# A decoder layer on eight cores: first inputs in packed transfers, more filling products, w1's sums later

## The chip, the cores and the metric

The kernel runs on all 8 cores of one Trainium2 chip, one program for all. Core c works on one half (128 tokens) of one of four sequences, together with the 128 tokens before it, which the recurrence needs. No core talks to another. The metric is the device time in microseconds of the slowest core.

## What is computed

One decoder layer on x of 4 x 256 tokens x 256 features. Cut to what matters:

```
# state-space part, DI = 512, N = 16, K = 4
hs, gate = split(x @ Win.T)                       # 512 + 512 channels
hs  = silu(causal_conv(hs, Wconv, K taps) + bconv)
dt_in, B, C = split(hs @ Wx.T)                    # 128 + 16 + 16
dt  = softplus(dt_in @ Wdt.T + bdt)
h_t = exp(-exp(A_log) * dt) * h_{t-1} + dt * B_t * hs    # for each channel and each of 16 states
y   = (sum_n C_t,n h_t,n + D * hs) * silu(gate)
x   = layernorm(x + y @ Wout.T)
# attention weights from ctx alone, applied to x
x   = layernorm(x + x @ softmax(q(ctx) k(ctx).T).T)
# feed-forward with ternary weights (mean of |W|) and 8-bit activations
x   = layernorm(x + bitlinear(silu(bitlinear(x, W1)), W2))
```

## The kernel before

Channels lie on the 128 partitions, in four chunks of 128 channels (DC = 4); tokens run along the free dimension (T = 256: 128 earlier ones and the core's own M = 128). Every engine has an instruction stream written out by hand; they meet at semaphores.

The front, up to the first scan, is what the change touches. SyncE issues the input transfers in a fixed order (L278 to L290): xT, vec (all small vectors), chunk 3 of win, ident, chunks 1 and 2 of win, wx, wbc, wdt, w1, wing, ctxT, wqk. ScalarE issues chunk 0 of win (L743). Each has its own semaphore.

TensorE runs warm_up (L313, WARM_UP products of ones into an unused bank), then proj for chunks 0, 3, 1, 2 (L319, line L325), then for i from 0 to 3 dt_input(i) and bc_input(i) (L337, L348), which sum the products of hs with wx and wbc over the chunks in the order 0, 1, 3, 2. Each waits for the next chunk of hs. Then come dt_proj(0) (L389), bc_transpose, dt_proj(1), the transposes of u and the inputs of the scan (L450). A float32 product is two instructions in the trace.

ScalarE waits for vec, computes exp(A_log) (L745), loads the table for silu (L746), and then runs first_tap(0), read_proj3, silu(0), first_tap(1), first_tap(2), silu(1), silu(3), silu(2). first_tap (L624) scales a projection by the last conv tap and adds the bias. The three earlier taps of chunks 0, 1 and 2 are on VectorE (earlier_taps, L915); those of chunk 3 are on GpSimd (taps3, L815), from a copy that read_proj3 makes.

VectorE runs constants, a copy of ident to bf16, earlier_taps for chunks 0, 1, 2, then abs_w1(0) and abs_w1(1) (L965: sums of |w1| over a quarter of it; the first waits for w1's transfer), read_xdt (L935, dtin), read_bc (L946), read_bcT (L950), dt_times_hs(0) (u), the first B diagonals (L956) and uT, and then the 32 scans (L1016), one for each pair of states of each chunk, with other work put at numbered slots between them. The other two sums of w1 are at slots 2 and 4. Once read_bc is done, SyncE stores C and B and reads them back broadcast to all partitions (L293 to L302), and then loads w2, wnat and woutT.

Of the kernel before, what the change touches and what calls it, by code (L numbers as in the profile page):

```python
# [95 lines left out]

WARM_UP = 3
FILL = {"acc": 14, "up": 13}

def decoder_layer(nc, xT_d, win_d, vec_d, ident_d, wx_d, wing_d, wbc_d, wdt_d, ctxT_d, wqk_d, wnat_d, woutT_d,
                  w1_d, w2_d, c_d, b_d, out_d):
    with ExitStack() as ctx:
# [3 lines left out]
        def sem(name):  # L107
# [3 lines left out]
        xT = sb("xT", [P, HK, T])  # L111
        win = sb("win", [P, DC, HK, P])
        vec = sb("vec", [P, V_ALL])
        ident = sb("ident", [P, P])
        wx = sb("wx", [P, DC, R])
        wing = sb("wing", [P, HK, DI])
        wbc = sb("wbc", [P, DC, BC_ROWS])
        wdt = sb("wdt", [P, DI])
        ctxT = sb("ctxT", [P, H])
        wqk = sb("wqk", [P, 2, P])  # L120
        wnat = sb("wnat", [P, HK, P])
# [80 lines left out]
        y_out = sb("y_out", [P, H])  # L202

        banks = [ctx.enter_context(nc.psum_tensor(f"bank{i}", [P, 512], F32)) for i in range(8)]

        ld = {n: sem("ld_" + n) for n in
              ["xT", "vec", "ident", "wx", "wing", "wbc", "wdt", "ctxT", "wqk", "wnat", "woutT", "woutT3", "w1", "w2"]
              + [f"win{c}" for c in range(DC)]}
        bank_full = [sem(f"bank{i}_full") for i in range(8)]
# [64 lines left out]
        def _(sp):  # L274
# [15 lines left out]
            load("wqk", wqk[:, :, :], wqk_d)  # L290

# [20 lines left out]
        def _(pe):  # L312
            def warm_up():  # L313

                pe.wait_ge(ones_ready, 1)
                for _ in range(WARM_UP):
                    nc.tensor.matmul(bank("bc")[:, 0:P], ones[:, 0:P], ones[:, 0:P], start=True, stop=True)

            def proj(c):  # L319
                name = f"proj{c}"  # L320
                if c == 0:
                    pe.wait_ge(ld["xT"], 16)
                pe.wait_ge(ld[f"win{c}"], 16)
                for k in range(HK):
                    mm = nc.tensor.matmul(bank(name)[:, 0:T], win[:, c, k, :], xT[:, k, :], start=(k == 0),  # L325
                                          stop=(k == HK - 1))
                mm.then_inc(full(name), 1)
# [9 lines left out]
            def dt_input(i):  # L337

                if i == 0:
                    pe.wait_ge(ld["wx"], 16)  # L340
                    wait_free(pe, "xdt")
                pe.wait_ge(hs_ready, i + 1)
                mm = nc.tensor.matmul(bank("xdt")[:, 0:T], wx[:, ORDER[i], :], hs[:, ORDER[i], :], start=(i == 0),  # L343
                                      stop=(i == DC - 1))
                if i == DC - 1:
                    mm.then_inc(full("xdt"), 1)

            def bc_input(i):  # L348

                if i == 0:  # L350
                    pe.wait_ge(ld["wbc"], 16)
                mm = nc.tensor.matmul(bank("bc")[0:BC_ROWS, 0:T], wbc[:, ORDER[i], :], hs[:, ORDER[i], :],
                                      start=(i == 0), stop=(i == DC - 1))
                if i == DC - 1:
                    mm.then_inc(full("bc"), 1)
# [256 lines left out]
        def _(act):  # L612
# [182 lines left out]
        def _(pool):  # L795
# [7 lines left out]
            def constants():  # L803
                nc.gpsimd.memset(mhalf[:, :], -0.5)
                nc.gpsimd.memset(phalf[:, :], 0.5)
                nc.gpsimd.memset(nround[:, :], -ROUND)
                nc.gpsimd.memset(decay[:, :, :, 0:1], 0.0).then_inc(tiles_ready, 1)
                link(nc.gpsimd.memset(bc_mask[:, :], 1.0))
                pool.wait_ge(ld["vec"], 16)
                nc.gpsimd.tensor_scalar(bc_mask[:, 0:M], bc_mask[:, 0:M], vec[0:BC_ROWS, V_PREFIX:V_PREFIX + 1], 1.0,  # L810
                                        ALU.mult, ALU.mult).then_inc(mask_ready, 1)
# [86 lines left out]
        def _(dve):  # L898
# [298 lines left out]
```

## Time and profile before

| | us |
|---|---|
| median of 3 runs | 88.27 (88.0 to 88.37) |
| profiled execution | 87.84 |
| its span, slowest core (core 2) | 86.0 |
| outside the span | 1.84 |
| spans of the eight cores | 84.5 to 86.0 |

Busy in the span of core 2: TensorE 69.0 us (80%), VectorE 64.0 (74%), ScalarE 60.2 (70%), GpSimd 43.0 (50%). In the 40 equal slices of 2.15 us VectorE is at 90% or more from the 12th to the 32nd; in the first nine no engine is busy throughout. Times in rows are counted from the start of the core's span. A timeline row gives start, duration, engine, line, operation, output and inputs, shapes and count; in square brackets stands how long the engine was idle before and what ended that. "PE" is TensorE's products, "DVE" VectorE, "ACT" ScalarE, "POOL" GpSimd, and "SPq" SyncE's queue of instructions.

### The profile page before, as it was taken

Reading aid. Unit: us, or ns where it says so; the run is one execution under the profiler, and the core shown is the slowest. Engines: PE = TensorE matmul, PEld = TensorE weight load, DVE = VectorE, ACT = ScalarE, POOL = GpSimd, SP = SyncE. Lnnn points to the kernel's source line nnn. Section 1 sums busy time; section 2 is a strip of 40 time slices with the busy share of each in tenths; the row PEclk is TensorE's granted clock in tenths of the full one; section 3 lists DMA queues with packets and bytes.
Section 4 is the critical chain, followed back from the end, with each engine's and each line's share of the span. In section 5 each row is a group of like instructions: output and inputs, shape, how many; then the busy total and the mean of one; then the engine's idle time right before and its main releaser. Section 6 shows DMA issues by size and latency. Waiting matters only on the chain.

```text
span 86.0 us, 1158 instructions; the slowest of 8 cores (84.5 to 86.0 us)
## 1 busy us (share of the span) xinstructions
PE 69.0 (80%) x348; PEld 50.1 (58%) x349; DVE 64.0 (74%) x109; ACT 60.2 (70%) x127; POOL 43.0 (50%) x65
## 2 busy tenths in 40 slices
PE   4369869786999976929999999999998869698700
PEld 4155723334876755819888899687886644143400
DVE  1013393856896999999999999999999729749360
ACT  4164757179999978999949999999996066153200
POOL 2010895006999974363778365998689004000020
PEclk9999999999999999999999999999999999999975
DMA  0778998101899970000000000000000000000001
GB/s 15 239 109 234 297 327 282 59 5 30 84 380 294 355 270 0 0 4 0 0 0 0 4 0 8 0 0 0 0 0 0 0 0 0 0 0 0 0 0 61
DMA packets 3209, 6.57 MB, mean 76 GB/s; under 512 B 498, under 2 KB 1924, under 8 KB 2948
## 3 DMA queue, kind: packets, MB, share of 16 engines
q1 hardware_dynamic: 3060, 6.38, 25.0%
q10 hardware_dynamic: 144, 0.13, 0.5%
q8 instruction: 2, 0.03, 0.2%
q14 instruction: 3, 0.02, 0.1%
HBM read 6.37 MB, written 0.14 MB: 76 GB/s over the span
## 4 chain that ended last, share of the span: by engine, by line
PE 23%; issue 22%; POOL 16%; DVE 14%; DMA 12%; ACT 5%; SPq 4%; POOLq 1%; ACTq 0%
POOL hc L866 12%; DMA w1f<-in_w 12%; PE bank L450 10%; SPq L276 4%; DVE h L1016 4%; PE bank L470 3%; POOL ub L854 2%; PE bank L333 2%; PE bank L389 2%; DVE u L974 2%; ACT L757 1%; POOL diag_B L840 1%; ACT decay L713 1%; PE bank L508 1%; PE bank L424 1%
## 5 line engine op out<-in xcount | busy, mean ns | idle before, releaser
L1016 DVE TENSOR_TENSOR_SCAN h<-decay,bank 128x512 f32<-128x512 f32 x28 | 32.6, 1203 | 2.0 <-PE bank L450 1.9
L866 POOL TENSOR_TENSOR hc<-h,Cb 128x256 f32<-128x256 f32 x31 | 24.3, 795 | 11.5 <-DVE h L1016 11.5
L450 PE MATMUL bank<-diag_B,uT 128*128 128x256 f32 x112 | 29.1, 384 | 1.1 <-DVE uT L978 0.5
L713 ACT ACTIVATE decay<-dt,negA 128x255 f32<-128x255 f32 x64 | 28.1, 499 | 0.0
L450 PEld LDWEIGHTS bank<-diag_B,uT 128*128 128x128 f32 x112 | 19.4, 190 | 4.2 <-POOL diag_B L840 1.0
L470 PE MATMUL bank<-ident,hc 128*128 128x128 f32 x64 | 12.1, 276 | 0.7 <-POOL hc L866 0.5
L470 PEld LDWEIGHTS bank<-ident,hc 128*128 128x128 f32 x64 | 8.3, 141 | 4.0 <-POOL hc L866 1.7
L840 POOL TENSOR_TENSOR diag_B<-ident,Bt 128x512 f32<-128x512 f32 x6 | 6.0, 1042 | 6.0 <-DVE diag_B L956 6.0
L325 PE MATMUL bank<-xT,win 128*128 128x256 f32 x16 | 5.4, 495 | 2.8 <-DMA win<-in_win 2.8
L325 PEld LDWEIGHTS bank<-xT,win 128*128 128x128 f32 x16 | 3.9, 256 | 4.2 <-DMA xT<-in_xT 2.5
L479 PE MATMUL bank<-w1q,identb 128*128 128x512 bf16 x26 | 5.9, 379 | 0.1
L1016 DVE TENSOR_TENSOR_SCAN h<-decay,ub 128x512 f32<-128x512 f32 x4 | 5.8, 1450 | 0.0
L915 DVE SCALAR_TENSOR_TENSOR conv<-bank,vec,conv 128x255 f32<-128x255 f32 (+2 forms) x9 | 4.2, 480 | 1.6 <-ACT conv L624 1.4
L854 POOL TENSOR_TENSOR ub<-u,Bb 128x512 f32<-128x512 f32 x4 | 5.1, 1278 | 0.0
L479 PEld LDWEIGHTS bank<-w1q,identb 128*128 128x128 bf16 x27 | 2.6, 98 | 3.1
L719 ACT ACTIVATE zT<-bank 128x128 f32<-128x128 f32 x4 | 1.1, 272 | 4.7 <-PE bank L499 4.7
L881 POOL TENSOR_TENSOR rstd<-vareps,mhalf 128x1 f32<-128x1 f32 x2 | 1.1, 554 | 5.3 <-DVE vareps L1099 5.3
L968 DVE TENSOR_REDUCE wsum<-w1f 128x1 f32<-128x512 f32 x4 | 2.6, 670 | 1.5 <-DMA w1f<-in_w 1.5
L909 DVE TENSOR_SCALAR negA<-negA 128x64 f32<-128x64 f32 x1 | 0.3, 292 | 4.3 <-ACT negA L745 4.3
L343 PE MATMUL bank<-hs,wx 128*128 128x256 f32 x8 | 2.7, 418 | 0.8 <-ACT hs L633 0.8
L871 POOL TENSOR_TENSOR std<-vareps,phalf 128x1 f32<-128x1 f32 x1 | 0.6, 566 | 5.5 <-DVE vareps L1048 5.5
L652 ACT ACTIVATE dt<-bank,vec 128x256 f32<-128x256 f32 x4 | 1.7, 471 | 2.2 <-PE bank L389 2.2
(135 smaller groups left out, 107.2 us busy)
## 6 DMA issues: line engine op xcount, KB each, us to landing
w1f<-in_w SPq DMA_DIRECT2D x1, 1024.0 KB, 10.2
w2f<-in_w SPq DMA_DIRECT2D x1, 1024.0 KB, 10.8
Cb<-c_rows SPq DMA_DIRECT2D x1, 768.0 KB, 7.5
wing<-in_wing SPq DMA_DIRECT2D x1, 512.0 KB, 11.0
win<-in_win SPq DMA_DIRECT2D x3, 128.0 KB, 6.2
woutT<-in_woutT SPq DMA_DIRECT2D x1, 384.0 KB, 9.8
xT<-in_xT SPq DMA_DIRECT2D x1, 256.0 KB, 4.0
wx<-in_wx SPq DMA_DIRECT2D x1, 256.0 KB, 6.6
```

Source lines behind the costliest of these rows:

```text
L276: sp.dma_start(dst, src).then_inc(ld[name], 16)
L325: mm = nc.tensor.matmul(bank(name)[:, 0:T], win[:, c, k, :], xT[:, k, :], start=(k == 0), stop=(k == HK - 1))
L343: mm = nc.tensor.matmul(bank("xdt")[:, 0:T], wx[:, ORDER[i], :], hs[:, ORDER[i], :], start=(i == 0), stop=(i == DC - 1))
L450: mm = nc.tensor.matmul(inputs(step).rearrange("p (j t) -> p j t", j=2)[:, :, half * M:(half + 1) * M], uT[:, c, half, :], diag_B[:, half, ...
L470: mm = nc.tensor.matmul(bank(f"y{c}")[:, 0:P], hc[:, step % HC_RING, j, :], ident[:, :], is_transpose=True, start=False, stop=(n + j == N ...
L479: nc.tensor.matmul(bank("q2T1"), identb[:, :], w1q[:, 0, 0:512], start=True, stop=True)
L713: a = nc.scalar.activation(decay[:, step % DECAY_RING, j, 1:T], dt[:, c, 1:T], ACT.Exp, scale=negA[:, i:i + 1])
L840: nc.gpsimd.tensor_tensor(diag_B[:, :, n, :], ident[:, :].unsqueeze(1).unsqueeze(1).to_broadcast([P, 2, 2, P]), Bt[:, :, n].unsqueeze(3).t ...
L854: nc.gpsimd.tensor_tensor(ub[:, turn % 2, :, :], u[:, c, :].unsqueeze(1).to_broadcast([P, 2, T]), Bb[:, POOL_PAIRS.index(n // 2), :, :], A ...
L866: nc.gpsimd.tensor_tensor(hc[:, step % HC_RING, :, :], h[:, step % H_RING, :, M:T], Cb[:, n:n + 2, :], ALU.mult).then_inc(hc_ready, 1)
L915: return nc.vector.scalar_tensor_tensor(out=conv[:, c, j:T], in0=bank(f"proj{c}")[:, 0:T - j], scalar=vec[:, V_CONV + c * K + K - 1 - j:V_ ...
L1016: nc.vector.tensor_tensor_scan(h[:, step % H_RING, :, :].rearrange("p j t -> p (j t)"), decay[:, step % DECAY_RING, :, :].rearrange("p j t ...
```

## The change

Seven things, all in the front:

- Inputs are laid side by side in memory and loaded together: win's chunk 0 with vec (one transfer, on ScalarE's queue), chunks 3 and 1, chunk 2 with ident, wx with wdt and wbc, ctxT with wqk. In place of 13 input transfers on SyncE and one on ScalarE before C and B are stored there are 7 and one. Rows of win's chunks are no longer pieces of 1 KB out of 4 KB.
- The waits follow: all that waited for vec waits for win0_vec, for ident for win2_ident; the first hs product waits for w_xbcdt, and the waits for wbc and wdt are gone.
- WARM_UP is 7 and not 3.
- stay_warm(i) puts 0, 5, 3 and 0 products of ones ahead of dt_input(0) to dt_input(3), into the bank of dt1, ahead of the wait for hs.
- On ScalarE first_tap(1) goes ahead of silu(0).
- On VectorE the copy of ident goes behind the conv taps.
- The first two sums of w1 move from ahead of read_xdt: one behind read_bc, one behind the second B diagonals.

```diff
-WARM_UP = 3
+WARM_UP = 7
+WAIT_FILL = (0, 5, 3, 0)
...
             load("xT", xT[:, :, :], xT_d)
-            load("vec", vec[:, :], vec_d)
-            load("win3", win[:, 3, :, :], win_d[:, 3, :, :])
-            load("ident", ident[:, :], ident_d)
-            load("win1", win[:, 1, :, :], win_d[:, 1, :, :])
-            load("win2", win[:, 2, :, :], win_d[:, 2, :, :])
-            load("wx", wx[:, :, :], wx_d)
-            load("wbc", wbc[:, :, :], wbc_d)
-            load("wdt", wdt[:, :], wdt_d)
+            load("win31", win31[:, :], win31_d)
+            load("win2_ident", win2_ident[:, :], win2_ident_d)
+            load("w_xbcdt", w_xbcdt[:, :], w_xbcdt_d)
             load("w1", w1f[:, :], w1_d)
             load("wing", wing[:, :, :], wing_d)
-            load("ctxT", ctxT[:, :], ctxT_d)
-            load("wqk", wqk[:, :, :], wqk_d)
+            load("ctx_wqk", ctx_wqk[:, :], ctx_wqk_d)
...
+            def stay_warm(i):
+
+                for _ in range(WAIT_FILL[i]):
+                    nc.tensor.matmul(bank("dt1")[:, 0:P], ones[:, 0:P], ones[:, 0:P], start=True, stop=True)
...
             def dt_input(i):
 
                 if i == 0:
-                    pe.wait_ge(ld["wx"], 16)
+                    pe.wait_ge(ld["w_xbcdt"], 16)
                     wait_free(pe, "xdt")
                 pe.wait_ge(hs_ready, i + 1)
...
             for i in range(DC):
+                stay_warm(i)
                 dt_input(i)
                 bc_input(i)
...
-            nc.scalar.dma_start(win[:, 0, :, :], win_d[:, 0, :, :]).then_inc(ld["win0"], 16)
-            act.wait_ge(ld["vec"], 16)
+            nc.scalar.dma_start(win0_vec[:, :], win0_vec_d).then_inc(ld["win0_vec"], 16)
+            act.wait_ge(ld["win0_vec"], 16)
...
             read_proj3()
+            first_tap(1)
             silu(0)
-            first_tap(1)
             first_tap(2)
...
             constants()
-            dve.wait_ge(ld["ident"], 16)
-            nc.vector.tensor_copy(identb[:, :], ident[:, :])
             earlier_taps(0)
             earlier_taps(1)
             earlier_taps(2)
-            abs_w1(0)
-            abs_w1(1)
+            dve.wait_ge(ld["win2_ident"], 16)
+            nc.vector.tensor_copy(identb[:, :], ident[:, :])
             read_xdt()
             read_bc()
+            abs_w1(0)
             read_bcT()
             dt_times_hs(0)
             first_B_diagonals(0)
             read_uT0()
             first_B_diagonals(1)
+            abs_w1(1)
```

## Rows read from the trace of the kernel before

**Rows 1.** Timeline of DVE, core 2 and core 5: first scans, core 5's dtin.
```profile
core 2 of [0, 1, 2, 3, 4, 5, 6, 7], span 86.0 us
20.84 1.22 DVE L1016 TENSOR_TENSOR_SCAN h<-decay,bank 128x512 f32<-128x512 f32 x1 [0.83 <-PE bank L450]
...
core 5 of [0, 1, 2, 3, 4, 5, 6, 7], span 84.5 us
19.34 1.22 DVE L1016 TENSOR_TENSOR_SCAN h<-decay,bank 128x512 f32<-128x512 f32 x1 [0.83 <-PE bank L450]
...
14.88 0.42 DVE L935 COPY dtin<-bank 128x256 f32<-128x256 f32 x1
```

**Rows 2.** Chain that ended last, core 2, from 0 to 21 us.
```profile
4.94 10.23 DMA w1f<-in_w
...
16.39 0.42 DVE dtin L935
```

**Rows 3.** Timeline of DVE, core 2, from 15 to 21 us.
```profile
15.19 1.28 DVE L968 TENSOR_REDUCE wsum<-w1f 128x1 f32<-128x512 f32 x2 [1.48 <-DMA w1f<-in_w]
...
16.71 0.41 DVE L946 TENSOR_TENSOR bc<-bank,bc_mask 48x256 f32<-48x256 f32 x1
17.91 0.19 DVE L950 COPY Bt<-bank 128x32 f32<-128x32 f32 x1 [0.79 <-PE bank L361]
...
19.53 0.47 DVE L956 TENSOR_SCALAR diag_B<-ident,Bt 128x128 f32<-128x128 f32 x2
```

**Rows 4.** Timeline of PE, core 2, from 0 to 16 us.
```profile
1.18 1.65 PE L317 MATMUL bank<-ones 128*128 128x128 f32 x6 [1.18 <-DVE ones L907]
...
5.04 3.37 PE L325 MATMUL bank<-xT,win 128*128 128x256 f32 x8 [2.21 <-DMA win<-in_win]
...
9.01 1.99 PE L325 MATMUL bank<-xT,win 128*128 128x256 f32 x8 [0.60 <-DMA win<-in_win]
...
10.84 0.59 PE L343 MATMUL bank<-hs,wx 128*128 128x256 f32 x2
...
12.79 0.70 PE L343 MATMUL bank<-hs,wx 128*128 128x256 f32 x2 [0.80 <-ACT hs L633]
...
15.17 0.70 PE L343 MATMUL bank<-hs,wx 128*128 128x256 f32 x2
```

**Rows 5.** Timeline of PE, core 0, from 0 to 16 us.
```profile
4.68 6.56 PE L325 MATMUL bank<-xT,win 128*128 128x256 f32 x16 [1.85 <-DMA win<-in_win]
```

**Rows 6.** Timeline of ACT, DVE and POOL, core 2, from 5 to 13 us.
```profile
5.38 1.28 ACT L746 ACT_TABLE_LOAD   x1
...
7.12 0.56 ACT L624 ACTIVATE conv<-bank,vec 128x256 f32<-128x256 f32 x1 [0.46 <-PE bank L325]
...
9.43 0.42 ACT L633 ACTIVATE hs<-conv 128x256 f32<-128x256 f32 x1 [0.15 <-DVE conv L915]
...
10.40 2.32 POOL L823 TENSOR_TENSOR conv<-conv,tap 128x255 f32<-128x255 f32 x3
...
10.77 2.94 DVE L915 SCALAR_TENSOR_TENSOR conv<-bank,vec,conv 128x255 f32<-128x255 f32 x6 [1.37 <-ACT conv L624]
```

**Rows 7.** Timeline of PE at 67 us, and its groups by shape (mean ns).
```profile
67.50 0.61 PE L493 MATMUL bank<-ident,vT 128*128 128x128 f32 x4
...
L493 PE MATMUL bank<-ident,vT 128*128 128x128 f32 x4 | 0.6, 275 | 0.0
```

**Rows 8.** wdt: issue, landings (cores 2, 5); stretches (last: clock, DMA share, GB/s).
```profile
4.46 0.43 SPq L276 DMA_DIRECT2D wdt<-in_wdt  x1
...
wdt<-in_wdt SPq DMA_DIRECT2D x1, 256.0 KB, 7.5
...
DMA to landing us min/median/max: 5.9/5.9/5.9
...
4.00:7.00 3.00, 1.96 (x5) 1.63 (x6) 0.29 (x1) 1.54 (x2) 0.37 (x1) 1.00 0.69 114
7.00:12.00 5.00, 4.39 (x17) 2.81 (x15) 2.74 (x7) 2.94 (x6) 2.85 (x5) 1.00 0.99 297
```

More of the change, by code:

```diff
@@ L111, in decoder_layer @@
         xT = sb("xT", [P, HK, T])
[L112 to L115, printed above, removed]
+        win0_vec = sb("win0_vec", [P, H + V_ALL])
+        win31 = sb("win31", [P, 2 * H])
+        win2_ident = sb("win2_ident", [P, H + P])
+        w_xbcdt = sb("w_xbcdt", [P, 2 * DI + DC * BC_ROWS])
         wing = sb("wing", [P, HK, DI])
[L117 to L120, printed above, removed]
+        ctx_wqk = sb("ctx_wqk", [P, 2 * H])
         wnat = sb("wnat", [P, HK, P])
@@ L202, in decoder_layer @@
         y_out = sb("y_out", [P, H])
+        vec = win0_vec[:, H:H + V_ALL]
+        ident = win2_ident[:, H:H + P]
+        win = {0: win0_vec[:, 0:H], 3: win31[:, 0:H], 1: win31[:, H:2 * H], 2: win2_ident[:, 0:H]}
+        win_load = {0: "win0_vec", 3: "win31", 1: "win31", 2: "win2_ident"}
+        wx, wdt = w_xbcdt[:, 0:DI], w_xbcdt[:, DI:2 * DI]
+        wbc = w_xbcdt[:, 2 * DI:2 * DI + DC * BC_ROWS]
         banks = [ctx.enter_context(nc.psum_tensor(f"bank{i}", [P, 512], F32)) for i in range(8)]
         ld = {n: sem("ld_" + n) for n in
-              ["xT", "vec", "ident", "wx", "wing", "wbc", "wdt", "ctxT", "wqk", "wnat", "woutT", "woutT3", "w1", "w2"]
-              + [f"win{c}" for c in range(DC)]}
+              ["xT", "win0_vec", "win31", "win2_ident", "w_xbcdt", "wing", "ctx_wqk", "wnat", "woutT", "woutT3", "w1", "w2"]}
         bank_full = [sem(f"bank{i}_full") for i in range(8)]
@@ L322, in proj @@
                     pe.wait_ge(ld["xT"], 16)
-                pe.wait_ge(ld[f"win{c}"], 16)
+                pe.wait_ge(ld[win_load[c]], 16)
                 for k in range(HK):
-                    mm = nc.tensor.matmul(bank(name)[:, 0:T], win[:, c, k, :], xT[:, k, :], start=(k == 0),
+                    mm = nc.tensor.matmul(bank(name)[:, 0:T], win[c][:, k * P:(k + 1) * P], xT[:, k, :], start=(k == 0),
                                           stop=(k == HK - 1))
@@ L339, in dt_input @@
                 if i == 0:
-                    pe.wait_ge(ld["wx"], 16)
+                    pe.wait_ge(ld["w_xbcdt"], 16)
                     wait_free(pe, "xdt")
                 pe.wait_ge(hs_ready, i + 1)
-                mm = nc.tensor.matmul(bank("xdt")[:, 0:T], wx[:, ORDER[i], :], hs[:, ORDER[i], :], start=(i == 0),
+                mm = nc.tensor.matmul(bank("xdt")[:, 0:T], wx[:, ORDER[i] * R:(ORDER[i] + 1) * R], hs[:, ORDER[i], :], start=(i == 0),
                                       stop=(i == DC - 1))
@@ L348, in bc_input @@
             def bc_input(i):
-                if i == 0:
-                    pe.wait_ge(ld["wbc"], 16)
-                mm = nc.tensor.matmul(bank("bc")[0:BC_ROWS, 0:T], wbc[:, ORDER[i], :], hs[:, ORDER[i], :],
+                mm = nc.tensor.matmul(bank("bc")[0:BC_ROWS, 0:T], wbc[:, ORDER[i] * BC_ROWS:(ORDER[i] + 1) * BC_ROWS], hs[:, ORDER[i], :],
                                       start=(i == 0), stop=(i == DC - 1))
@@ L385, in dt_proj @@
                 if part == 0:
-                    pe.wait_ge(ld["wdt"], 16)
                     wait_read(pe, "xdt")
@@ L808, in constants @@
                 link(nc.gpsimd.memset(bc_mask[:, :], 1.0))
-                pool.wait_ge(ld["vec"], 16)
+                pool.wait_ge(ld["win0_vec"], 16)
                 nc.gpsimd.tensor_scalar(bc_mask[:, 0:M], bc_mask[:, 0:M], vec[0:BC_ROWS, V_PREFIX:V_PREFIX + 1], 1.0,
@@ L828, in skip_diagonals @@
             def skip_diagonals():
-                pool.wait_ge(ld["ident"], 16)
+                pool.wait_ge(ld["win2_ident"], 16)
                 for c in range(DC):
@@ L1165 @@
     wxT = get("L0_attn_Wx").T
+    flat = lambda a: a.reshape(P, -1)
+    beside = lambda *a: np.ascontiguousarray(np.concatenate(a, 1))
+    win = winT[:, :DI].reshape(HK, P, DC, P).transpose(2, 1, 0, 3).reshape(DC, P, H)
+    wbc = rows(np.concatenate([wxT[:, R + N:], np.zeros((DI, B_ROW - N), wxT.dtype), wxT[:, R:R + N]], 1))
     shared = {
-        "win": np.ascontiguousarray(winT[:, :DI].reshape(HK, P, DC, P).transpose(1, 2, 0, 3)),
-        "ident": np.eye(P, dtype=np.float32), "wx": rows(wxT[:, :R]), "wing": rows(winT[:, DI:]),
-        "wbc": rows(np.concatenate([wxT[:, R + N:], np.zeros((DI, B_ROW - N), wxT.dtype), wxT[:, R:R + N]], 1)), "wdt": np.ascontiguousarray(get("L0_attn_Wdt").T),
-        "wqk": np.ascontiguousarray(np.stack([get("L0_xattn_Wq").T, get("L0_xattn_Wk").T], 1)),
+        "win31": beside(win[3], win[1]), "win2_ident": beside(win[2], np.eye(P, dtype=np.float32)),
+        "w_xbcdt": beside(flat(rows(wxT[:, :R])), get("L0_attn_Wdt").T, flat(wbc)), "wing": rows(winT[:, DI:]),
         "wnat": rows(np.ascontiguousarray(get("L0_attn_Wout")[:, DI - P:])), "woutT": rows(get("L0_attn_Wout").T),
@@ L1184 @@
         tokens = np.concatenate([before, x[b, half * M:(half + 1) * M]], 0)
-        cores.append({"xT": rows(tokens.T), "vec": np.ascontiguousarray(vec),
-                      "ctxT": np.ascontiguousarray(ctx[b].T), **shared})
-    order = ["xT", "win", "vec", "ident", "wx", "wing", "wbc", "wdt", "ctxT", "wqk", "wnat", "woutT", "w1", "w2"]
+        cores.append({"xT": rows(tokens.T), "win0_vec": beside(win[0], vec),
+                      "ctx_wqk": beside(ctx[b].T, get("L0_xattn_Wq").T, get("L0_xattn_Wk").T), **shared})
+    order = ["xT", "win0_vec", "win31", "win2_ident", "w_xbcdt", "wing", "ctx_wqk", "wnat", "woutT", "w1", "w2"]
     nc = bacc.Bacc("TRN2", target_bir_lowering=False, num_devices=1)
```

7 lines of the change are left out of this document (3 added, 4 removed).

## The prediction

> **What bounds the kernel now.** I read the spans of the cores first, then for each core the start of its first scan, then the chain of waits of the slowest core up to that scan, and only then the single engines. The first scan (DVE, L1016) starts at 20.84 us on core 2, whose span is 86.0, and at 19.34 on core 5, whose span is 84.5 [rows 1]. These are the latest and the earliest of eight cores, and what follows the first scan is 65.2 us on both. So the part behind the first scan is the same whatever came before it, the front counts one for one, and the question is only what this change does to the first 20.84 us of the slowest core.
>
> The chain through that front [rows 2] runs over w1's transfer (issued at 4.94, landed 10.23 us later), two sums of w1 on DVE, and then the copy of dtin at 16.39. From that copy to the first scan is 20.84 - 16.39 = 4.45 us, and core 5 has 19.34 - 14.88 = 4.46 [rows 1]: also a constant. I call the start of that copy D. The whole case is where D goes. On core 2 DVE idled 1.48 us for w1 and summed for 1.28 [rows 3], while TensorE's last product for xdt began with the pair at 15.17 and was over at 15.17 + 0.70 = 15.87 [rows 4]. Without the sums D would be 15.87 and not 16.39: w1 costs 0.52 us on this core, and TensorE stands right behind it.
>
> Behind TensorE stands the conv chain. Product pairs for hs follow each other every 1.19 us (12.79 to 15.17 for two of the four chunks), after 0.80 us of waiting for the second hs [rows 4]. On core 0 sixteen of them took 6.56 us, 0.41 each, so it stayed at the lower level for nearly all its projections [rows 5].
>
> **The change part by part.** *w1's sums.* They leave the place ahead of dtin: 0.52 us on core 2. Both are still paid by DVE. The first goes between bc's copy and Bt's. DVE is idle there from 16.71 + 0.41 = 17.12 to 17.91, 0.79 us [rows 3], for a sum of 0.64 (half of 1.28), so it is nearly hidden; with its own latency I put 0.05 to 0.1 us on the chain. If w1 has not landed by then (15.17 now), Bt, u and everything behind it wait. The second goes behind the diagonals, which end at 19.53 + 0.47 = 20.00, ahead of the scan at 20.84: 0.84 of idle for 0.64, hidden.
>
> *Warm-up.* Three products (six instructions, 1.65 us from 1.18 [rows 4]) become seven, fourteen instructions: 1.65 + 8 x 0.21 = 3.4 us, to about 4.6, when the data come at 5.04 anyway. Nothing waits for them. TensorE now works almost unbroken from 1.18, not from 5.04, 3.9 us earlier. On core 2 its rate rose about 3 us after unbroken work began, on core 0 at the earliest some 5 us after 4.68 [rows 4, 5]. From 1.18 this gives a rise between 4.2 and 7. Within that range the first projection is done 1.1 us (warm) or 2.08 us (cold, 5.04 to ACT's tap at 7.12 [rows 4, 6]) after its start.
>
> *What this frees is limited by ACT.* The table load that its taps need ends at 5.38 + 1.28 = 6.66 [rows 6], and it hangs on vec, which is now part of the first chunk's transfer and lands with it, about where both land now. So the first tap moves from 7.12 to 6.7 at best, and stays near 7.1 where the clock is late.
>
> *hs.* From the tap at 6.7: DVE's three taps end at about 8.7 and are followed at once by the next chunk's, which now start at 10.77 [rows 6]. first_tap(1) now runs ahead of silu(0), behind read_proj3, at about 8.1 to 8.7, just in time if win31 has landed by 6. The first hs is ready at about 9.2 (now 9.43 + 0.42 = 9.85 [rows 6]). If the clock is late, proj3 and proj1 are ready later, first_tap(1) ends at about 9.6, and since silu(0) is now queued behind it the first hs is ready at about 10.05. The second hs comes 1.5 us after the first (three taps of 0.49), the third from POOL, whose additions end at 10.40 + 2.32 = 12.72 now, 5.6 us after the first tap's start [rows 6]; they would end at 11.5 to 12.7, and the hs behind them comes at 12.0 to 13.2.
>
> *Fills.* Five and three products of 128x128 stand ahead of the second and the third hs products. In the queue they run before the wait for hs, so they are not free where hs is already there. Four such instructions take 0.61 us, of which 0.275 is the last one's own [rows 7], so 0.11 each; five products are ten instructions, 1.1 us, and three are 0.66. From the first hs product on, D is then 3 x 1.19 + 0.70 + 1.1 + 0.66 = 6.03 us later; today it is 15.87 - 10.84 = 5.03 [rows 4]. The second hs comes 0.3 us after the first pair ends, the third before it is wanted, so some 1.4 us of the fills is pure cost. What the early projections gain, the fills largely eat.
>
> *Transfers.* Thirteen issues on SP before C become seven, of 0.43 us each with gaps; wdt's bytes are issued at 2.1 instead of 4.46 [rows 8]. The order of the bytes is the same. dt_input(0) waited for wx alone; it now waits for wx, wbc and wdt together. wdt's bytes landed at 4.46 + 7.5 = 12.0 on core 2 and at 4.45 + 5.9 = 10.35 on core 5 [rows 8]. If nothing about the rate changed, the first hs product would start there. But core 2 moved only 114 GB/s from 4 to 7 us with its DMA engines 0.69 busy, and 297 GB/s from 7 to 12 [rows 8]. Rows of 380, 512 and 1024 B become rows of 1.4 to 4.9 KB, about half the packets for the same bytes. If half of the lost time goes, (297 - 114)/297 x 3 us / 2 = 0.9 us, it lands at 11.1 on core 2; if all of it, 10.2 and 9.2 with the earlier issue. The unknown is bounded at 9 and 12. I take 10 or less, near the first hs, because both the low stretch and the late issue are attacked at once; this is the weakest step.
>
> What does the Trainium skill say? "DMA: Bandwidth & Descriptors", section Bandwidth, holds that transfers under 64 KB are descriptor-dominated and gives 138 GB/s at 64 KB against 341 at 1 MB: by that the 47.5 and 64 KB transfers of vec and ident cost more than their bytes, and folding them in brings the later ones forward by, as an estimate from that page, under 1 us. The trace agrees in direction only: the slow stretch from 4 to 7 us is where these small transfers run, and their separate cost no row shows. The sum does not use it.
>
> **The sum.** With loads in time, D is the first hs product plus 6.03: 9.22 + 6.03 = 15.25 on a core with an early clock, 10.07 + 6.03 = 16.1 on one with a late clock. With 0.07 for w1's sum in the chain these are 15.3 and 16.2. The slowest of eight cores is nearer the second, and I take 15.8. Against 16.39 that is 0.6 less: the profiled execution of 87.84 (span 86.0 and 1.84 around it) becomes 87.25. The median of the runs is 88.27, 0.43 above the profiled one; on it 0.6 less is 87.7.
>
> **The rivals.** *Slower: the packed w_xbcdt lands after the first hs.* Then D is its landing plus 6.03 and all 1.76 us of fill is added to it. It decides from a landing of 10.3 on the slowest core on (16.39 - 0.07 - 6.03). At 11.1, D is 17.2, 0.8 more: 89.1; at 12.0 it is 1.7 more, 90.0. For it speaks wdt's landing now, 10.35 to 12.0, and that the slowest core decides; against it the earlier issue and the slow stretch that longer rows may shorten. The Trainium skill, same page, section "Why a DMA increments its semaphore by 16 and not by 1", says that only the full 16 means that all data landed: no part of a packed transfer can be used earlier. By that rule the wait is for wdt's bytes though wx's are enough; no run here shows a transfer used in part.
>
> *No change.* The slowest core has a late clock and win31 late (its first use needs both chunks now), the first hs comes at 10.3 to 10.5, D is 16.3 to 16.5: 88.2 to 88.4. For it speaks that core 0 spent nearly all its projections at the lower rate [rows 5].
>
> *Faster than forecast.* All cores are warm by 5 and the loads are quick: D is 15.3 on all, 1.1 less: 87.2. If in addition the fills cost less than 0.11 each it goes to 86.9.
>
> **How the numbers follow.** Forecast (D of 15.5 to 16.2) 0.50, of which 0.1 falls within 0.5%; faster than that 0.08; no change 0.14; late w_xbcdt 0.28. About 0.5%, 0.44 us, is what a measurement of this kernel can tell from no change. So faster 0.48, within 0.24, slower 0.28. The range takes in the first three cases and the late landing up to 11.1: 86.9 to 89.1. The likeliest case alone is 87.3 to 88.1.
>
> **What would show it.** Right: the first scan on the slowest core at about 20.3; span minus first scan still 65.2; no wait for w1 ahead of dtin; the first L325 group at 0.25 per instruction on some cores; dtin waiting for TensorE; the second and third hs products starting right behind fills with no idle time. Wrong: an idle TensorE ahead of the first hs product that ends with w_xbcdt; a Bt copy that waits for w1; a remainder other than 65.2; or hs products waiting behind the fills for ACT, which would mean that the fills are free and D comes earlier than I say.

## The result

The changed kernel takes 89.22 us (88.6 to 89.51, 4 runs) where the kernel before, run beside it, takes 88.13 (87.79 to 88.37). Its ratio is 1.012, with a 95% interval of 1.007 to 1.017. It is 1.1 us slower; I had forecast 0.6 faster and a range that ended at 89.1. The profiled execution took 89.51 us, with a span of 87.7. In some executions the cores of one die show a lower granted clock and the time is some per cent longer; the ratios and their intervals leave such executions out, the medians do not, so where the two disagree the ratio counts.

The spans of the cores, from the profile of the changed kernel:

```profile
core 0: 87.0 us, clock 0.987
core 1: 84.7 us, clock 0.991
core 2: 85.0 us, clock 0.988
core 3: 85.5 us, clock 0.984
core 4: 84.5 us, clock 0.985
core 5: 85.2 us, clock 0.988
core 6: 87.7 us, clock 0.973
core 7: 85.8 us, clock 0.997
```

Six cores are at 84.5 to 85.8, about where the eight were before (84.5 to 86.0). Two are far behind, and the slowest is the time. What answers to [rows 1] is on core 6 and core 1 the first scan and, ahead of it, the copy of dtin; the timeline of VectorE of both (here and below, rows that a reading does not need are left out between those shown):

```profile
core 6 of [0, 1, 2, 3, 4, 5, 6, 7], span 87.7 us
18.02 0.42 DVE L935 COPY dtin<-bank 128x256 f32<-128x256 f32 x1 [3.39 <-PE bank L346]
18.93 0.67 DVE L968 TENSOR_REDUCE wsum<-w1f 128x1 f32<-128x512 f32 x1
22.42 1.22 DVE L1016 TENSOR_TENSOR_SCAN h<-decay,bank 128x512 f32<-128x512 f32 x1 [0.24 <-PE bank L449]
...
core 1 of [0, 1, 2, 3, 4, 5, 6, 7], span 84.7 us
15.09 0.42 DVE L935 COPY dtin<-bank 128x256 f32<-128x256 f32 x1 [3.71 <-PE bank L346]
19.48 1.22 DVE L1016 TENSOR_TENSOR_SCAN h<-decay,bank 128x512 f32<-128x512 f32 x1 [0.24 <-PE bank L449]
```

Span less first scan is 65.3 and 65.2 us, as before, and so it is on five of the other six cores; core 4 has 64.2. From dtin to the first scan it is 4.40 and 4.39, against 4.45: the two sums of w1 are behind dtin now and cost nothing there. DVE no longer waits for w1 but 3.4 to 3.7 us for TensorE. All of the loss is ahead of dtin, where TensorE's timeline answers to [rows 4] and [rows 5]. Core 6, the slowest, then core 0, then core 1, one of the quick ones:

```profile
core 6 of [0, 1, 2, 3, 4, 5, 6, 7], span 87.7 us
1.17 3.36 PE L315 MATMUL bank<-ones 128*128 128x128 f32 x14 [1.17 <-DVE ones L907]
6.62 1.10 PE L328 MATMUL bank<-xT,win_vec 128*128 128x256 f32 x4 [2.09 <-DMA win_vec<-in_win_vec]
7.56 3.35 PE L328 MATMUL bank<-xT,win 128*128 128x256 f32 x8
10.70 1.30 PE L328 MATMUL bank<-xT,win_ident 128*128 128x256 f32 x4
11.95 0.67 PE L346 MATMUL bank<-hs,w_xbcdt 128*128 128x256 f32 x2
13.12 1.38 PE L320 MATMUL bank<-ones 128*128 128x128 f32 x10
14.34 0.60 PE L346 MATMUL bank<-hs,w_xbcdt 128*128 128x256 f32 x2
15.43 0.94 PE L320 MATMUL bank<-ones 128*128 128x128 f32 x6
16.20 0.60 PE L346 MATMUL bank<-hs,w_xbcdt 128*128 128x256 f32 x2
17.29 0.70 PE L346 MATMUL bank<-hs,w_xbcdt 128*128 128x256 f32 x2
...
core 0 of [0, 1, 2, 3, 4, 5, 6, 7], span 87.0 us
5.32 2.05 PE L328 MATMUL bank<-xT,win_vec 128*128 128x256 f32 x4 [0.79 <-DMA win_vec<-in_win_vec]
7.16 3.07 PE L328 MATMUL bank<-xT,win 128*128 128x256 f32 x8
10.07 1.03 PE L328 MATMUL bank<-xT,win_ident 128*128 128x256 f32 x4
11.28 0.67 PE L346 MATMUL bank<-hs,w_xbcdt 128*128 128x256 f32 x2 [0.19 <-ACT hs L633]
...
core 1 of [0, 1, 2, 3, 4, 5, 6, 7], span 84.7 us
4.83 1.10 PE L328 MATMUL bank<-xT,win_vec 128*128 128x256 f32 x4 [0.30 <-DMA win_vec<-in_win_vec]
5.77 1.89 PE L328 MATMUL bank<-xT,win 128*128 128x256 f32 x8
8.99 0.69 PE L346 MATMUL bank<-hs,w_xbcdt 128*128 128x256 f32 x2 [0.47 <-DMA w_xbcdt<-in_w_xbcdt]
```

Two things are to be seen. First, the fills (L320) follow each hs product at once and the next hs product follows the fills without idle time: hs was there. From the first hs product to dtin it is 18.02 - 11.95 = 6.07 us on core 6 and 15.09 - 8.99 = 6.10 on core 1, against 5.55 on the slowest core before (16.39 - 10.84 [rows 2, 4]), of which w1 was 0.52. Second, the first hs product itself is at 9.0 on core 1 and at 11.3 and 12.0 on cores 0 and 6. Core 6 got its first data at 6.5 us, 1.6 later than any core of the profiled execution before, after 2.09 us without work. It had the higher clock (four instructions in 1.10) and lost it: eight instructions then take 3.35 us where core 1 takes 1.89. The stretches of core 6, with the granted clock as the third number from the end:

```profile
4.50:7.80 3.30, 1.21 (x7) 1.08 (x7) 0.28 (x1) 1.28 (x2) 0.37 (x1) 1.00 0.90 268
7.80:11.20 3.40, 3.40 (x10) 2.69 (x9) 1.45 (x3) 1.93 (x5) 1.42 (x4) 0.51 0.96 304
```

The packed transfers themselves were as quick as hoped. From 4 to 7 us core 6 moved 235 GB/s, where core 2 before had 114 [rows 8]; over the eight cores it is 171 to 261 against 98 to 184; w_xbcdt landed at 8.9 to 10.1 us on the eight cores, w1 at 12.3 to 13.5 (before 13.5 to 15.2).

### The profile page after: what moved, and what is told of

Its sections match the earlier page's. It is cut to its first block, busy times and chain, and to the rows that moved or that the text cites. A ratio compares the mean times of both kernels' runs of the same rounds, so it can differ in the third digit from the quotient of the medians.

```text
span 87.7 us, 1199 instructions; the slowest of 8 cores (84.5 to 87.7 us)
## 1 busy us (share of the span) xinstructions
PE 72.6 (83%) x372; PEld 53.8 (61%) x373; DVE 64.0 (73%) x109; ACT 60.1 (68%) x127; POOL 43.0 (49%) x65
## 4 chain that ended last, share of the span: by engine, by line
PE 36%; issue 20%; POOL 16%; DVE 12%; DMA 7%; ACT 5%; POOLq 1%; ACTq 0%
POOL hc L866 12%; PE bank L449 10%; DMA win_vec<-in_win_vec 7%; PE bank L328 6%; DVE h L1016 4%; PE bank L469 3%; PE bank L353 3%; PE bank L320 2%; PE bank L346 2%; POOL ub L854 2%; PE bank L336 2%; PE bank L388 2%; DVE u L974 2%; ACT L757 1%; POOL diag_B L840 1%
## 5 line engine op out<-in xcount | busy, mean ns | idle before, releaser
L866 POOL TENSOR_TENSOR hc<-h,Cb 128x256 f32<-128x256 f32 x31 | 24.3, 795 | 11.5 <-DVE h L1016 11.5
L469 PE MATMUL bank<-win_ident,hc 128*128 128x128 f32 x64 | 12.1, 276 | 0.7 <-POOL hc L866 0.5
L469 PEld LDWEIGHTS bank<-win_ident,hc 128*128 128x128 f32 x64 | 8.3, 141 | 4.0 <-POOL hc L866 1.6
L840 POOL TENSOR_TENSOR diag_B<-win_ident,Bt 128x512 f32<-128x512 f32 x6 | 6.0, 1043 | 6.8 <-DVE diag_B L956 6.8
L915 DVE SCALAR_TENSOR_TENSOR conv<-bank,win_vec,conv 128x255 f32<-128x255 f32 (+2 forms) x9 | 4.2, 481 | 3.2 <-ACT conv L624 2.9
L315 PE MATMUL bank<-ones 128*128 128x128 f32 x14 | 3.4, 433 | 1.2 <-DVE ones L907 1.2
L315 PEld LDWEIGHTS bank<-ones 128*128 128x128 f32 x14 | 3.1, 331 | 1.2 <-DVE ones L907 1.2
L652 ACT ACTIVATE dt<-bank,win_vec 128x256 f32<-128x256 f32 x4 | 1.7, 471 | 3.0 <-PE bank L388 3.0
L328 PE MATMUL bank<-xT,win 128*128 128x256 f32 x8 | 3.3, 594 | 0.0
## 6 DMA issues: line engine op xcount, KB each, us to landing
w1f<-in_w SPq DMA_DIRECT2D x1, 1024.0 KB, 10.8
w2f<-in_w SPq DMA_DIRECT2D x1, 1024.0 KB, 10.4
woutT<-in_woutT SPq DMA_DIRECT2D x1, 384.0 KB, 10.4
```

The source lines that it names most:

```text
L328: mm = nc.tensor.matmul(bank(name)[:, 0:T], win[c][:, k * P:(k + 1) * P], xT[:, k, :], start=(k == 0), stop=(k == HK - 1))
L469: mm = nc.tensor.matmul(bank(f"y{c}")[:, 0:P], hc[:, step % HC_RING, j, :], ident[:, :], is_transpose=True, start=False, stop=(n + j == N ...
L840: nc.gpsimd.tensor_tensor(diag_B[:, :, n, :], ident[:, :].unsqueeze(1).unsqueeze(1).to_broadcast([P, 2, 2, P]), Bt[:, :, n].unsqueeze(3).t ...
L866: nc.gpsimd.tensor_tensor(hc[:, step % HC_RING, :, :], h[:, step % H_RING, :, M:T], Cb[:, n:n + 2, :], ALU.mult).then_inc(hc_ready, 1)
L915: return nc.vector.scalar_tensor_tensor(out=conv[:, c, j:T], in0=bank(f"proj{c}")[:, 0:T - j], scalar=vec[:, V_CONV + c * K + K - 1 - j:V_ ...
```

## The experiments

Ratios are against the kernel before, run beside it on the same chip, each with its 95% interval. Medians of different experiments can be from different chips, so ratios are compared. "Packed" means the changed kernel's transfers.

**Take the fills away, or add them alone.** To the changed kernel:

```diff
-WAIT_FILL = (0, 5, 3, 0)
+WAIT_FILL = (0, 0, 0, 0)
```

> The changed kernel with no products ahead of the hs products (0, 0, 0, 0); all else as changed. Theory (fills): in the changed kernel the copy of dtin starts 6.07 to 6.10 us after the first hs product on both core 1 (8.99 to 15.09) and core 6 (11.95 to 18.02). Without the ten and six instructions it should be 4.7 to 5.0, so the median falls by 1.1 to 1.4 us, from 89.2 to about 88.0, and every core gains. Rival (late start of data and clock): the slowest core is slow because its first transfer landed late or its TensorE stayed at the lower clock; then the fills matter little where hs is late, the gain is under 0.5 us and the median stays at 88.7 or more. Rival (fills keep the clock up): without them hs products take 0.42 us per instruction on some cores, and the time is no lower than 89.2.

Measured: 87.96 us, ratio 0.995 (0.991 to 0.998). From 1.012 that is 1.8%, or 1.6 us, more than I expected (between the medians it is 1.3). On its eight cores dtin starts 4.3 to 4.8 us after the first hs product, not 6.1. The fills theory stands, and taking 16 instructions out turns the change from slower to just faster.

To the kernel before, WAIT_FILL and stay_warm alone were added:

> The kernel before with the 5 and 3 products ahead of the second and third hs products and nothing else. TensorE idled 0.5 to 0.96 us ahead of the second hs product there and not at all ahead of the third; ten instructions at 0.11 and six at 0.11 are 1.1 and 0.66. Expected on the chain: 1.1 - 0.8 + 0.66 + about 0.1 = 1.0 to 1.1 us, less what w1's sums hide (0 to 0.5 on the slowest core), so 0.7 to 1.1 us slower: 88.9 to 89.3. Rival: fills replace waiting only and cost nothing, 88.2; or they bring the clock up earlier on late cores and it is faster.

Measured: 88.76 us, ratio 1.007 (1.004 to 1.011), so 0.6 us, just below what I expected. The way from the first hs product to dtin is 5.99 to 6.00 us on all eight cores; without the fills it was 4.8 to 5.9. Part of them only replaces waiting, for hs and for w1. Core 5, its slowest:

```profile
11.07 0.59 PE L349 MATMUL bank<-hs,wx 128*128 128x256 f32 x2
11.59 0.63 PE L358 MATMUL bank<-hs,wbc 128*48 128x256 f32 x2
12.16 1.38 PE L323 MATMUL bank<-ones 128*128 128x128 f32 x10
13.37 0.60 PE L349 MATMUL bank<-hs,wx 128*128 128x256 f32 x2
```

**Warm-up back to 3.** To the changed kernel, WARM_UP = 3:

> The changed kernel with 3 warm-up products instead of 7, fills kept. If the longer warm-up helps as forecast, the clock rises later again (7.4 to 10.5 us, as before the change), the first hs product comes about 1 us later on most cores, and the median rises by 0.5 to 1.0 us to about 90. If the slowest of eight cores has a late clock either way (as cores 0 and 6 of the changed kernel), most spans grow but the slowest does not: 89.0 to 89.5.

Measured: 89.90 us, ratio 1.021 (1.019 to 1.023). Spans are 86.1 to 88.1; the clock rose at 8.2 to 11.5 us. So the longer warm-up helps (no core here is under 86.1, six of the changed kernel's are), and it does not make up for the fills.

**w1's sums alone.** To the kernel before:

```diff
-            abs_w1(0)
-            abs_w1(1)
             read_xdt()
             read_bc()
+            abs_w1(0)
...
             first_B_diagonals(1)
+            abs_w1(1)
```

> The kernel before with only the first two sums of w1 moved to their new places. By the trace of before they cost 0.5 us on cores 2 and 6 (1.07 there) and nothing on cores 0, 1, 3 and 5; with 0.07 put back into the chain the median should fall by 0.2 to 0.5 us, to 87.6 to 87.9. Rival: w1's landing is now waited for ahead of Bt, nothing is gained, 88.1 or more.

Measured: 88.11 us, ratio 0.999 (0.996 to 1.002): nothing. That is the rival's number, but not its mechanism: from dtin to the first scan it is 4.45 or 4.46 us on all eight cores, so no Bt waited for w1. In its profile the slowest core, core 4, had a late clock (rise at 11.2) and dtin at 16.35 behind TensorE. Where the clock is late, TensorE is as late as w1.

**Packing alone.** The changed kernel with warm-up, fills, taps, ident and w1's sums as before:

> Only the packed transfers, all else (3 warm-ups, no fills, order of the taps, w1's sums, ident's copy) as before the change. If packing brings the loads forward as the changed kernel's trace suggests (w_xbcdt at 8.9 to 10.1 against wdt at 10.3 to 12.0, w1 at 12.4 to 13.5 against 13.5 to 15.2), w1's sums are off the chain on their own and the median falls by 0.3 to 0.6 us, to about 87.7. If packing is what made core 6's first transfer land at 6.3 and not 4 to 4.7, some cores show this here too and the slowest core is later: 88.5 or more.

Measured: 88.45 us, ratio 1.004 (1.000 to 1.007): no gain, rather a small loss. w1 landed by 13.5, so nothing waited for it, but xT landed at up to 5.61. The slowest core, core 7, ahead of its first projection:

```profile
5.93 2.05 PE L328 MATMUL bank<-xT,win_vec 128*128 128x256 f32 x4 [3.10 <-DMA win_vec<-in_win_vec]
```

**Warm-up alone.** To the kernel before, WARM_UP = 7:

> The kernel before with 7 warm-up products instead of 3 and nothing else. In the changed kernel going from 7 to 3 cost 0.7 us (89.2 to 89.9). Theory (the warm-up helps whatever the loads): 0.3 to 0.7 us faster than before, 87.5 to 87.9, with the clock's rise at 4 to 7.5 us on most cores instead of 7.4 to 10.5. Rival (it only repairs what the packed loads and fills spoil): no difference, 88.0 to 88.3, since TensorE waits for win's chunks 1 and 2 (6.8 to 9.3) whatever its clock.

Measured: 87.95 us, ratio 0.995 (0.991 to 0.999). The rises are at 4.0 to 7.0. That is less than the clock gives: TensorE's last product for xdt was over 0.3 to 1.0 us before dtin on seven of the eight cores, which were waiting for w1's sums. On core 1, the slowest, DVE summed w1 right up to dtin's copy.

```profile
14.48 1.28 DVE L968 TENSOR_REDUCE wsum<-w1f 128x1 f32<-128x512 f32 x2 [1.62 <-DMA w1f<-in_w]
15.68 0.41 DVE L935 COPY dtin<-bank 128x256 f32<-128x256 f32 x1
```

**All but packing and fills.** To the kernel before: WARM_UP = 7, first_tap(1) ahead of silu(0), ident's copy and w1's sums moved.

> The changed kernel with the loads of before and without fills: 7 warm-ups, first_tap(1) ahead of silu(0), ident's copy behind the taps, w1's sums moved. With packed loads and no fills the median was 87.96. If packing hurts by making the first transfer late on some core (xT landed at 5.4 to 6.3 on some cores of every packed kernel, at 4.8 or less before), this is 0.3 to 0.8 us faster than 87.96: 87.2 to 87.7. If packing helps by bringing win's chunks and wx forward (win2 at 6.7 to 7.9 instead of 6.8 to 9.3), this is slower than 87.96: 88.0 to 88.4.

Measured: 87.69 us, ratio 0.989 (0.982 to 0.996). It agrees with packing being harmful, but the interval overlaps that of the packed kernel without fills (0.991 to 0.998), so this pair alone does not show it. Its slowest core, core 3, paused 0.69 us ahead of its data and took the lower clock through the projections:

```profile
1.18 3.36 PE L317 MATMUL bank<-ones 128*128 128x128 f32 x14 [1.18 <-DVE ones L907]
5.22 6.17 PE L325 MATMUL bank<-xT,win 128*128 128x256 f32 x16 [0.69 <-DMA win<-in_win]
11.57 0.67 PE L343 MATMUL bank<-hs,wx 128*128 128x256 f32 x2 [0.19 <-ACT hs L633]
```

**What makes the first transfer late?** Three variants, all packed, without fills. Rows of the first chunk padded from 1404 to 1536 B:

> The changed kernel without fills, with the rows of the first chunk and vec padded from 1404 to 1536 B. If the late first landings of packed kernels come from rows of a length that is no multiple of 512 B, xT and this transfer land at 4.8 or earlier on all cores again and the median falls from 87.96 to about 87.3. If not, landings up to 5.4 to 6.3 stay and the median is 87.8 to 88.1.

Measured: 88.33 us, ratio 0.999 (0.994 to 1.003), no better than unpadded; xT landed at up to 6.1. The length of these rows is not it. With vec as a transfer of its own, second behind xT, and third behind win31:

```diff
+            load("vec", vec[:, :], vec_d)
             load("win31", win31[:, :], win31_d)
...
-            nc.scalar.dma_start(win0_vec[:, :], win0_vec_d).then_inc(ld["win0_vec"], 16)
+            nc.scalar.dma_start(win0[:, :], win0_d).then_inc(ld["win0"], 16)
```

> The changed kernel without fills, with vec as a transfer of its own again, second on SP behind xT, and chunk 0 of win alone on ScalarE's queue; the other transfers stay packed. On 10 of 40 cores of the packed kernels xT landed later than 5.05 us, on none of 40 cores of the others. Theory (a large second transfer right behind xT takes its turn from it): with vec's small one in between, xT lands by 5.0 on all cores and the median falls from about 88.0 to 87.3 to 87.6. Rival (the later long rows do it): late landings up to 6 us stay, 87.9 to 88.3.

> As the run before it, with vec issued third, behind the 256 KB transfer of chunks 3 and 1. If the large transfer right behind xT is what delays xT, late landings (over 5.05 us on a quarter of the cores) come back here though chunk 0 is alone; if it was chunk 0 with vec in one transfer (179 KB on ScalarE's queue, beside xT), they are gone here too. In both cases the exponential of A and the table load behind it wait for vec some 0.4 us longer: 0.1 to 0.4 us slower than the run before.

Measured: 87.25 us, ratio 0.987 (0.977 to 0.996), with vec second; 88.33, ratio 0.998 (0.993 to 1.003), with vec third. The order of the medians would suit the large transfer right behind xT, but the evidence is weak. The first interval overlaps that of the packed kernel without fills (0.991 to 0.998); xT still landed after 5.2 us on one core of eight in the first and on two in the second; and in the second vec itself landed at 5.5 to 6.6 us instead of 4.0 to 5.7, so that the table load ended at 7.1 to 8.2 instead of 5.6 to 7.3 and the taps behind it were late for that reason alone. Over the twenty profiles, one execution each, xT landed after 5.2 us on 13 of 56 cores with vec packed (the latest at 6.3), on 4 of 24 with the other transfers packed and vec apart (5.4), and on none of 80 with the transfers of before (5.1 at the latest). That packing makes first data late on some cores is shown; which transfer does it, and by what, stays open.

**Order of silu(0).** The unpacked kernel above with silu(0) ahead of first_tap(1):

> The kernel without packing and fills (87.69) with silu(0) ahead of first_tap(1) again. On a core with an early clock first_tap(1) then starts 0.4 us later and with it the second chunk's taps, and the second hs is what TensorE waits for: 0.3 to 0.5 us slower, 88.0 to 88.2. Rival (the slowest core has a late clock and there first_tap(1) waits for the projection anyway): no difference, 87.5 to 87.8.

Measured: 87.75 us, ratio 0.995 (0.990 to 1.000), against 0.989 (0.982 to 0.996). The medians agree with the rival, no difference; the ratios do not tell, as their intervals overlap.

**Close the pause.** The unpacked kernel with 9 warm-ups instead of 7:

> The kernel without packing and fills (7 warm-ups, first_tap(1) ahead of silu(0), w1's sums and ident's copy moved; 87.69) with 9 warm-up products instead of 7. One of its eight cores in the profile had its clock rise at 9.8 us, the others by 7.3, and that one was the slowest. If the pause between the last warm-up product (about 4.6) and the first data (4.3 to 5.2) is what makes a core miss the early rise, two more (0.85 us at the lower clock, to 5.4) close it: all rises by 7.5, slowest core 0.5 to 1 us earlier, the other cores up to 0.8 later: 87.2 to 87.6. If not, the late start alone costs 0.2 to 0.6: 87.9 to 88.2.

Measured: 86.40 us, ratio 0.977 (0.970 to 0.985), a larger gain than I expected. Every core had its rise by 7.2 us, and the slowest, core 4, begins its projections with no idle time:

```profile
1.18 4.21 PE L317 MATMUL bank<-ones 128*128 128x128 f32 x18 [1.18 <-DVE ones L907]
5.17 4.64 PE L325 MATMUL bank<-xT,win 128*128 128x256 f32 x16
10.00 0.67 PE L343 MATMUL bank<-hs,wx 128*128 128x256 f32 x2 [0.19 <-ACT hs L633]
...
14.85 0.42 DVE L935 COPY dtin<-bank 128x256 f32<-128x256 f32 x1 [2.18 <-PE bank L343]
```

Sixteen instructions take 4.64 us where the core above took 6.17. The same kernel on another chip:

> The same kernel as in e11, on this chip and with more rounds: 1.8 to 2.4% under the kernel before if it was no accident of four runs; all eight cores with the clock's rise by 7.5 us.

Measured: 86.90 us, ratio 0.979 (0.973 to 0.985). It holds; all rises came by 7.0. Against seven warm-ups (0.982 to 0.996) the intervals of this pair still overlap a little; the packed pair that follows is clear of that.

The changed kernel with 9 warm-ups, with and without fills:

> The changed kernel with 9 warm-up products instead of 7; packed loads and fills kept. Theory (the slowest core is one that missed the early rise in the pause before its data): the rises that came at 9.5 and 11.25 us come by 7.5, the slowest core gains 1 to 1.5 us, the median falls from 89.2 to 87.9 to 88.4. The fills still cost their 1.4, so it does not reach the 86.4 of the unpacked kernel with 9 warm-ups and no fills. Rival (on packed loads xT can land at 6.3, later than the ninth product ends at 5.4, and the pause is still there): 88.7 to 89.2.

> The changed kernel with 9 warm-ups and no fills. Against e13 it gives the fills' price when the clock is early: 1.2 to 1.5 us less than e13. Against the 87.96 with 7 warm-ups it gives the pause's price on packed loads: 0.8 to 1.4 us, so 86.6 to 87.2. If packed loads still make single cores miss the rise, only 0.2 to 0.5: 87.5 to 87.8.

Measured: 88.23 us, ratio 0.996 (0.991 to 1.000) with fills, 87.49 us, ratio 0.977 (0.969 to 0.987) without. Two more products alone take the changed kernel from 1.012 to 0.996. The two intervals are clear of each other. In the profile four of eight cores still pause. On three the rise came before the pause, at 4.1 to 5.0, and they kept the clock; the slowest, core 7, with xT at 6.0, had its rise at 9.8:

```profile
6.35 2.04 PE L328 MATMUL bank<-xT,win_vec 128*128 128x256 f32 x4 [0.96 <-DMA win_vec<-in_win_vec]
```

The ratios put the fills at 1.8% again. For the kernel with vec apart and second, without fills:

> Packed loads with vec apart and second, 9 warm-ups, no fills. With 7 warm-ups it was 87.25. If both effects are the same one seen twice (a core misses the rise when its data are late), the ninth product adds 0.3 to 0.6: 86.6 to 86.9, about the 86.4 of the unpacked kernel. If packing brings something of its own once the clock is early (w_xbcdt is the last wait ahead of the first hs product), it is slower than the unpacked one by 0.2 to 0.5, since the first hs product waits for all of it at 9.5 to 10.2 where wx landed at 8.6 to 9.8.

Measured: 86.56 us, ratio 0.977 (0.972 to 0.982): the same as unpacked. With nine warm-ups these kernels show neither a cost nor a gain from packing beyond the half to one per cent that the intervals leave open.

**More still.** The unpacked kernel with 11 warm-ups:

> The unpacked kernel without fills with 11 warm-ups instead of 9 (86.4). At the lower clock they end at 6.2 to 6.3, 1 us after most cores' data. If only the pause counts, nothing is gained and cores with a late rise start their projections later: 0.3 to 0.8 us slower, 86.7 to 87.2. If more work ahead brings the rise earlier still, 86.2 or less.

Measured: 87.25 us, ratio 0.986 (0.980 to 0.991), 0.7 to 0.8% behind 9, with intervals that overlap.

The profiles show what limits next. In three kernels with the small transfers and an early clock (seven warm-ups with silu(0) first, nine again, eleven) the slowest core is the one whose chunk 1 of win landed last of the eight, at 8.8 to 8.9 us, and TensorE waited 1.0 to 1.8 us for it. With packed transfers chunk 1 landed by 7.7 on every core. So packing has a gain there beside its late first data; no run separates the two.

**Warm-up of 9 alone.** To the kernel before, WARM_UP = 9:

> The kernel before with 9 warm-up products instead of 3 and nothing else. Early clock on all cores moves the first hs product to 9 to 10; but w1's sums stand ahead of dtin and w1 lands at 13.5 to 15.1, so dtin starts at 15.1 to 16.0 on the cores where it lands late. Between the 7 warm-ups alone (0.4% faster) and the kernel of e17: 0.6 to 1.2% faster, 0.7 to 1.2 us slower than e17. If w1's move is worth nothing here either, it equals e17.

Measured: 88.89 us, ratio 1.004 (0.998 to 1.011). I had expected a gain, and there is none, though the first hs product comes at 9.6 to 10.2 us on seven of eight cores. On these dtin starts at 15.1 to 16.3. Core 6 shows why: its first hs product is at 9.64, and DVE waits for w1 and sums it.

```profile
14.74 1.28 DVE L968 TENSOR_REDUCE wsum<-w1f 128x1 f32<-128x512 f32 x2 [1.82 <-DMA w1f<-in_w]
15.94 0.41 DVE L935 COPY dtin<-bank 128x256 f32<-128x256 f32 x1
```

TensorE's last product for xdt was over 0.8 to 1.1 us before dtin on five of the eight cores; with w1's sums moved, in the run of nine warm-ups beside it, dtin follows that product by 0.04 us on all eight.

So w1's move alone gives nothing (0.999), the warm-up alone nothing (1.004), and both, with the moves of taps and ident, 2.1 to 2.3% (0.979, 0.977). The warm-up and w1's move each remove one of two waits that end at nearly the same time. The share of taps and ident is not measured: with them the second hs product starts 1.2 to 1.6 us after the first, here 1.4 to 2.4. The slowest core here, core 3, got win's chunks 1 and 2 only at 10.0 and 10.3 us and lost its clock around that wait: the granted clock is 0.50 from 10.4 to 13.8, and its first hs product comes at 13.25.

```profile
10.02 3.43 PE L325 MATMUL bank<-xT,win 128*128 128x256 f32 x8 [2.05 <-DMA win<-in_win]
```

## Why the prediction was wrong

**The bound was right.** What follows dtin is constant, and each microsecond ahead of it counts once on the slowest core. On the slowest core of each of the twenty profiles 65.2 to 65.4 us follow the first scan and 4.4 to 4.5 lie between dtin and it. Other cores have exceptions, the changed kernel's core 4 (64.2) among them, which the forecast had called a sign of being wrong; none of them was the slowest.

**The fills were priced right, in part by luck.** 6.03 us from the first hs product to dtin was forecast, 6.07 to 6.10 measured. On core 6 the fills took 1.22 and 0.77 us (13.12 to 14.34, 15.43 to 16.20), 1.99 and not 1.76, and the products of hs the remaining 4.08 and not 4.27; the two errors cancel. "Some 1.4 us of the fills is pure cost" was measured as 1.6 by the ratios. For the quick cores the sum held: "15.3 and 16.2" for dtin, 15.1 to 16.2 measured on six cores. But on four of these hs was there in time and the first hs product waited 0.2 to 0.9 us longer for w_xbcdt.

**The step that failed** is "The slowest of eight cores is nearer the second, and I take 15.8", and under it "From 1.18 this gives a rise between 4.2 and 7". The copy of dtin was at 18.02 on the slowest core, 2.2 us later. The longer warm-up does not secure an early rise. It ends at 4.5 us, and a core whose data come later pauses: core 0 for 0.79 us, with its rise at 9.5, core 6 for 2.09, with its rise in time at 4.4 but a fall at 7.8 and a new rise at 11.2. Their first hs products came at 11.28 and 11.95, not by 10.07. TensorE itself is the limit there: its sixteen projection instructions ended at 11.1 and 12.0. [rows 5] had shown this for a late clock (4.68 + 6.56 = 11.24), while the late case of my sum took 10.07 from ACT's chain. Two more warm-up products, which shorten the pause or close it, took the same kernel from 1.012 to 0.996 without touching the loads or the fills.

**Under that lies a second miss**: I wrote that the first chunk with vec "lands with it, about where both land now". It did on six cores, came at 5.2 on core 0 and at 6.5 on core 6. On core 6 this is the larger part: its projections began at 6.62 and not at 5.04, 1.58 of the 1.88 us by which its first hs product is behind 10.07. On core 0 they began 0.28 later, and the other 0.93 is the clock. I had read the landing times of one execution, 4.0 to 4.7 for xT, as a property of the transfer, and asked of packing only when its last bytes arrive.

**The rivals.** The late w_xbcdt fell: it landed at 8.9 to 10.1 us, my value of "10 or less" was nearly right, and the two slowest cores did not wait for it. Its sign, an idle TensorE ahead of the first hs product that ends with w_xbcdt, did show on the six quick cores (up to 1.09 us), where it did not set the time. The Trainium skill, "DMA: Bandwidth & Descriptors", section Bandwidth, calls transfers under 64 KB descriptor-dominated, from measurements of transfers issued by GpSimd. The traces agree in direction: 171 to 261 against 98 to 184 GB/s from 4 to 7 us. No run separates the small transfers. "No change" had the right mechanism, a late clock and a late first hs on the slowest core, though not its late win31, and was priced 1.5 us too low: first hs at 10.3 to 10.5 there, 11.95 measured.

**w1's sums** were priced at 0.52 us on one core of one execution. Over the runs their move alone was worth nothing, since TensorE is as late on the slowest core. With an early clock they held dtin up by 0.3 to 1.0 us on seven of eight cores (seven warm-ups alone) and by 0.8 to 1.1 on five (nine alone). I had seen that TensorE "stands right behind it" and counted the 0.52 in the chain of core 2 all the same.

## What to carry to other kernels

The time of eight cores is the time of the unluckiest one, so a step with two outcomes is to be priced by its bad outcome as soon as one core in eight shows it. Work that only keeps an engine busy has to last until the latest of its data, not until the usual one, and hardly longer (eleven products were no better than nine), and it must not stand ahead of a wait in an in-order queue where the data may already be there. When two waits end within half a microsecond of each other, removing one shows nothing: try both together before either is given up.

## What the runs showed of the hardware that I had not expected

- The eight kernels with seven warm-ups have 64 cores. On 12 of them TensorE paused for 0.65 us or more between warm-up and first data. Where the clock had not yet risen when the pause began, on eight of the 12, it rose only at 8.9 to 12.4 us. Where it had risen before, at 4.0 to 4.4 on the other four, it stayed up through the pause, and only core 6 of the changed kernel, with the longest (2.09 us), lost it behind it. Of the 52 cores with a shorter pause or none 51 had their rise by 7.4; the one other, at 10.8, had no pause, so a pause is not the only cause.
- Waits of 2.05 and 2.09 us were followed by a fall to the lower level (granted clock 0.50 and 0.51 in the stretch behind them). Waits of 1.5 to 1.8 us after the rise were followed by none. But the kernels of before with seven or nine warm-ups alone fell to 0.50 at 18.2 to 19.2 us on five of 16 cores, with no wait over 1.2 us in the 7 us ahead of it. Their first scan came 0.8 to 0.9 us later after dtin and the part behind it was 0.8 to 0.9 shorter, so the end did not move.
- The first transfer of a program landed between 3.6 and 6.3 us for the same 256 KB, and landings after 5.2 came only in kernels whose next transfers were packed.
